# Two more pairs of an expert chunk multiplied in rounded parts, their differences taken by GpSimd

### What is the reference?

```python
t = t + _L0_ffn_ref(_ln_t(t), ...)
...
scores = jnp.einsum('bsd,de->bse', x, gate_w) + gate_b
probs = jax.nn.softmax(scores, axis=-1)
...
h = jax.nn.gelu(jnp.einsum('bsd,edh->ebsh', x, w1) + b1[:, None, None, :], approximate=False)
y = jnp.einsum('ebsh,ehd->ebsd', h, w2) + b2[:, None, None, :]
out = jnp.einsum('bse,ebsd->bsd', masked, y)
```

### What does the change do?

Pairs 2 and 3 leave `WHOLE` for a new group, `POOL_SPLIT`. TensorE multiplies them in three rounded parts, ScalarE runs a second GELU pass for each (its condition `n not in WHOLE` is unchanged), and GpSimd takes their differences, the first ahead of its wait for the normalisation's factors and the second between its normalisations of chunks one and two.

```diff
-WHOLE = (0, 1, 2, 3)
+WHOLE = (0, 1)
+POOL_SPLIT = (2, 3)
...
 def splits(n):
 
-    return sum(i not in WHOLE for i in range(n + 1))
+    return sum(i not in WHOLE + POOL_SPLIT for i in range(n + 1))
...
             pool.wait_ge(ln2_rstd, 1)
             normalise(2, x2t, normed2)
+            def split(n):
+                pool.wait_ge(gelu_done, n + 1)
+                pool.tensor_tensor(pair_of(h_lo, n), pair_of(hf, n), pair_of(h_hi, n).bitcast(F32),
+                                   ALU.subtract).then_inc(pool_split, 1)
+
+            split(2)
             pool.wait_ge(ln2_rstd, 2)
             for k in range(PH, NT):
+                if k == 2 * PH:
+                    split(3)
                 if owner2(k) == 2:
                     normalise(k, x2t, normed2)
...
             def split(n):
-                if n in WHOLE:
+                if n in WHOLE + POOL_SPLIT:
                     return
...
                 if n in WHOLE:
                     pe.wait_ge(gelu_done, n + 1)
+                elif n in POOL_SPLIT:
+                    pe.wait_ge(w_lo, 2 * E)
+                    pe.wait_ge(pool_split, n - POOL_SPLIT[0] + 1)
                 elif n < NB * NPAIR - 1:
                     pe.wait_ge(w_lo, 2 * E)
                     pe.wait_ge(h_split, splits(n))
```

More of the change, by code:

```diff
@@ L243, in build @@
         gb_in = [sem(f"gb_in{c}") for c in range(NB)]
-        l1_done, gelu_done, h_split, l2_done = (sem(n) for n in ("l1_done", "gelu_done", "h_split", "l2_done"))
+        l1_done, gelu_done, h_split, pool_split, l2_done = (
+            sem(n) for n in ("l1_done", "gelu_done", "h_split", "pool_split", "l2_done"))
         last_l1, last_gelu, last_split = sem("last_l1"), sem("last_gelu"), sem("last_split")
```

### What did one profiled run look like?

One profiled execution on the slowest core, in us unless ns is written; L12 is line 12 of the kernel. 1 busy time (PEld: TensorE's weight loads), 2 busy tenths in 40 slices (PEclk: granted clock), 3 DMA queues, 4 the chain that ended last, 5 costly groups with the idle time before them and its releaser, 6 DMA issues.

```text
span 130.1 us, 1863 instructions
## 1 busy us (share of the span) xinstructions
PE 123.1 (95%) x604; PEld 91.1 (70%) x605; DVE 107.7 (83%) x283; ACT 82.5 (63%) x127; POOL 31.1 (24%) x50
## 2 busy tenths in 40 slices
PE   6869999999999999999999999999999999999980
PEld 2235744667898877556788877867778877889950
DVE  4399949999677989999878599999977959696992
ACT  0453777966593247399697777765677667758710
POOL 8279529994008300290000000000000000000000
PEclk9999999999999999999999999999999999999999
DMA  4999900000000000000176999003000010001001
GB/s 101 264 268 208 224 9 0 5 0 0 0 3 0 5 0 3 0 0 0 26 213 153 255 246 250 7 0 99 14 5 0 0 57 0 0 0 57 3 5 57
DMA packets 4233, 8.24 MB, mean 63 GB/s; under 512 B 1950, under 2 KB 3310, under 8 KB 4128
## 3 DMA queue, kind: packets, MB, share of 16 engines
q1 hardware_dynamic: 3822, 7.68, 24.4%
q10 hardware_dynamic: 402, 0.45, 1.3%
HBM read 7.17 MB, written 0.96 MB: 62 GB/s over the span
## 4 chain that ended last, share of the span: by engine, by line
PE 65%; DVE 20%; issue 6%; ACT 5%; DMA 2%; DVEq 0%; ACTq 0%
PE psum L954 14%; PE psum L958 13%; PE psum L955 13%; PE psum L1008 7%; PE psum L1172 5%; DVE qkc L712 5%; PE psum L998 3%; DVE qkc L895 3%; PE psum L974 3%; DMA xte<-xt 2%; DVE vc L724 2%; DVE h_lo L877 2%; DVE xs L905 2%; DVE pooled L674 2%; PE psum L967 2%
## 5 line engine op out<-in xcount | busy, mean ns | idle before, releaser
L877 DVE TENSOR_TENSOR h_lo<-hf,h_hi 128x960 fp32r<-128x960 f32 (+1 forms) x25 | 27.8, 1115 | 9.2 <-ACT hf L531 8.3
L530 ACT ACTIVATE h_hi<-psum 128x960 fp32r<-128x960 f32 (+1 forms) x25 | 23.5, 940 | 17.0 <-PE psum L958 17.0
L531 ACT ACTIVATE hf<-psum 128x960 f32<-128x960 f32 (+1 forms) x29 | 27.1, 936 | 2.0 <-PE psum L958 2.0
L954 PE MATMUL psum<-xn_hi,w_hi 97*128 97x480 f32 (+1 forms) x60 | 23.6, 393 | 0.0
L958 PE MATMUL psum<-xn_lo,w_hi 97*128 97x480 f32 (+1 forms) x60 | 22.4, 374 | 0.0
L955 PE MATMUL psum<-xn_hi,w_lo 97*128 97x480 f32 (+1 forms) x60 | 22.3, 371 | 0.0
L954 PE MATMUL psum<-h_hi,w_hi 128*96 128x480 f32 (+1 forms) x52 | 19.4, 372 | 0.1
L955 PE MATMUL psum<-h_hi,w_lo 128*96 128x480 f32 (+1 forms) x52 | 19.2, 369 | 0.0
L958 PE MATMUL psum<-h_lo,w_hi 128*96 128x480 f32 (+1 forms) x52 | 19.2, 369 | 0.0
L954 PEld LDWEIGHTS psum<-xn_hi,w_hi 97*128 97x128 f32 x60 | 11.3, 188 | 2.7 <-issue 0.5
L1008 PE MATMUL psum<-xn,pars 97*96 97x480 f32 (+1 forms) x30 | 12.6, 555 | 0.3 <-ACT xn L407 0.3
(11 more groups left out here) (158 smaller groups left out, 183.2 us busy)
## 6 DMA issues: line engine op xcount, KB each, us to landing
gb<-gates SPq DMA_DIRECT2D x4, 720.0 KB, 7.0
xs<-x SPq DMA_DIRECT2D x1, 900.0 KB, 8.2
out<-xs SPq DMA_DIRECT2D x5, 180.0 KB, 2.0
xn<-gates SPq DMA_DIRECT2D x1, 720.0 KB, 13.3
w1s<-w SPq DMA_DIRECT2D x1, 576.0 KB
w2s<-w SPq DMA_DIRECT2D x1, 576.0 KB, 11.4
xte<-xt SPq DMA_DIRECT2D x2, 270.0 KB, 5.7
xte<-xt SPq DMA_DIRECT2D x2, 180.0 KB, 3.3
```

What stands on the lines that cost most here:

```text
L530: act.activation(pair_of(h_hi, n), src, ACT.Gelu)
L531: act.activation(pair_of(hf, n), src, ACT.Gelu).then_inc(gelu_done, 1)
L877: dve.tensor_tensor(pair_of(h_lo, n), pair_of(hf, n), pair_of(h_hi, n).bitcast(F32), ALU.subtract).then_inc(h_split, 1)
L954: pe.matmul(o, w_h, m_h, start=start, stop=False)
```

### What were the times without the change?

| what | value |
|---|---|
| median of 3 runs | 132.19 us |
| the profiled execution's own time | 132.14 us |
| its span in the trace | 130.1 us |
| PE, matmuls | 123.1 us busy (95%) |
| DVE | 107.7 us busy (83%) |
| ACT | 82.5 us busy (63%) |
| POOL | 31.1 us busy (24%) |
| granted TensorE clock | full in all 40 slices |

### What happened to the run time?

The kernel now needs 2.5% more time.

The kernel became slower: 135.55 us against 132.16 us (medians of six runs each), a ratio of 1.0252 with a 95% interval of 1.0234 to 1.0270, or 3.4 us. Two of each kernel's six executions ran at a lower mean TensorE clock and took longer (136.6 and 138.0 us before, 138.0 and 138.2 us after); the ratio is that of the other four. The span of the profiled execution grew from 130.1 to 133.7 us.

A forecast was written before the change was run, and what follows sets the result against it. The prediction took TensorE to set the time from 47 to 71 us: 0.62 us saved there, of which 0.2 us is left after overlapping waits for the gates and GpSimd's difference, giving 132.0 us, within 131.4 to 132.9 us.

The forecast's parts named there:

- TensorE bounds this stretch: From 47 to 71 us the chain of waits is nearly all matmuls; TensorE's gain or loss there reaches the end.
- A pair in parts saves TensorE 0.31 us: Whole pair 1.61 us to the next job, in parts 1.30; two pairs give back 0.62 us of TensorE.
- ScalarE's second pass: Free for the third pair; for the fourth, GELU ends about 58.15 us, tanh and gates up to 0.95 us later (61.7).
- GpSimd takes 2.3 us for a difference: GpSimd's 128x960 subtraction, estimated by scaling its own subtraction's time with columns: 2.3 us.
- The difference of the third pair: GpSimd's subtraction from 53.3 to 55.6 us, wanted by TensorE at 57.0 us, so in time.
- The difference of the fourth pair: GpSimd's subtraction from 58.15 to about 60.45 us, wanted at 60.0: TensorE waits 0.45 us, hidden with the gates' wait.
- The way to the other side: GpSimd takes 3.1 us, or it and VectorE slow each other at the gates; layer two 0.6 us later, kernel 132.8 us.
- Both sides of the sum: TensorE's savings against added waits, each under a microsecond; a move over 2% (2.6 us) hardly possible, slower 0.02.
- 0.2 us of the gain is left: Of TensorE's 0.62 us, 0.2 remains: fourth pair's layer two ends at 61.75 us; gates' transpose previously began at 61.93.

### Why was the prediction wrong?

The forecast was 132.0 us (131.4 to 132.9) with a chance of 0.02 for slower by over 2%; the kernel took 135.55 us.

The main cause of the loss: GpSimd's two subtractions of 128x960 (2.24 us each), for the third and the fourth pair (n = 2 and 3), stopped VectorE in the middle of short chains that ScalarE and TensorE were waiting for. One instruction of 120x16 (`rs_u`, in the chain of the normalisation's factors) took 2.10 us instead of 0.17, another of 120x80 (`gden`, in the chain of the gates) took 1.65 instead of 0.32, each ending with the subtraction. With both subtractions left out, and with them TensorE's wait for them (the third product then takes the rounded half, and the differences are missing), the changed kernel took 132.17 us, the time of before. With them put back on data that nobody uses or waits for, it took 135.5 to 136.9 us. The subtraction for the third pair alone gave 134.04 us, that for the fourth alone 133.45 us: 1.9 and 1.3 us over 132.17, against 3.4 for both. Between the gates and the end the loss stayed: their transpose on TensorE came 3.1 us later than before, and the profiled execution ended 3.5 us later.

With each subtraction replaced by two memsets of about the same total length the kernel took 132.5 to 133.5 us, with one execution at 137.5, and `rs_u` took 0.17 us again.

This is what the Trainium skill states in "SBUF — State Buffer", section "Who interferes with whom": VectorE's second pair of ports to SBUF (the memory on the chip that these engines work on) is GpSimd's only one, whoever starts first keeps it for the whole instruction, and a VectorE instruction with two SBUF inputs contends with a GpSimd instruction that reads SBUF, "not with one that only writes it". The traces can't show the ports, but they agree on who is held: `rs_u`, a `scalar_tensor_tensor` that takes one tile as both its inputs, took 2.10 us beside a subtraction that had started first and 0.17 us beside a memset. The same section says that a `tensor_scalar` can contend through its two-port mode, and asks there for no read on GpSimd's side: four of them took 1.78 us beside the memset against 1.04 without one. `gden`, held by the subtraction, is a `tensor_scalar` too.

Point by point:

- *TensorE bounds this stretch, and what it gains or loses reaches the end.* True of the trace of before, but with little in hand: the gates were ready 1.2 us ahead of their transpose. In the changed kernel the chain of waits runs through VectorE and ScalarE from 46 to 65 us.
- *A pair in parts saves TensorE 0.31 us.* Right: layer two of the third pair took 1.30 us, from 56.98 to 58.28 us, and 1.61 before.
- *ScalarE's second pass makes the tanh and the gates up to 0.95 us later.* Right, a little high: with both subtractions left out the tanh came 0.82 us and the gates 0.68 us later than before.
- *GpSimd takes 2.3 us for a difference.* It took 2.24.
- *The difference of the third pair runs from 53.3 to 55.6 us, is wanted at 57.0, and so costs nothing.* This is the step that failed. The difference was there in time (53.24 to 55.48 us), but it was judged only by who waits for its result. VectorE was in the chain of the normalisation's factors, and its held instruction made them 1.93 us late. ScalarE's normalisations and its GELU of the fourth pair followed, and TensorE stood idle for 1.19 us waiting for that GELU. Without the subtractions it didn't wait there.
- *The difference of the fourth pair costs TensorE a wait of 0.45 us, hidden behind the gates.* The wait was of that size (0.33 us with this subtraction alone, which ran from 58.20 to 60.45 us), but the same step failed: the gates were taken to be ready at 61.7 us, and the subtraction held their chain for another 1.3 us. With it alone TensorE waited 1.07 us more for the gates, until 63.14 us. The way to the other side named the interference of GpSimd and VectorE, but charged 0.6 us for it, for the gates' chain alone.
- *Both sides of the sum are under a microsecond, so a move of over 2% is hardly possible.* The sum had no term for the holds, 1.93 and 1.33 us.
- *0.2 us of the gain is left.* It isn't, even without any subtraction: the gates and two instructions of VectorE behind them came late by about as much as TensorE was early, and layer two of the fifth pair started at 63.34 us where it had started at 63.35.

Not the cause: TensorE's clock, which was granted at 0.78 from 60 to 65 us in the profiled execution. With the subtractions on unused data the clock there was 1.00 and the span 133.6 us, against 133.7. Nor TensorE's wait for the difference: there it waited for none. Other executions of the changed kernel at a mean clock of 1.000 and of 0.987 took 135.36 and 135.37 us.

The trace of before had a sign of it, in small: one of VectorE's steps towards the gates (`gdif`, 120x320, two inputs) took 0.60 us while GpSimd normalised, and 0.49 in the changed kernel with GpSimd idle; of eight instructions of one shape (`vc`, 96x288, two inputs) with a median of 0.51 us the last two ran while GpSimd subtracted, and one of them took 0.93, the other 0.51. Beside GpSimd's short instructions (0.5 to 0.9 us) such a hold is small; beside one of 2.24 us it isn't.

### What carries over to other kernels?

An elementwise instruction moved to GpSimd isn't free because GpSimd is idle: charge up to its whole length to whatever two-input or `tensor_scalar` work VectorE has in that stretch, and look at whether that is a chain of short, dependent instructions. Ask not only who waits for its result, but which instruction of VectorE will start while it runs, and who waits for that. And when an engine gets ahead, follow the gain beyond the next wait: here, with both subtractions left out, three short waits on VectorE's queue took all of it back.

### What did the runs show of the hardware?

- A hold may be far longer than the work held: beside a GpSimd subtraction of 2.24 us a VectorE instruction of 0.17 us took 2.10.
- It also goes the other way. In the run in which GpSimd only wrote, its normalisations (120x96, 0.46 us in the median) took up to 2.82 us while VectorE ran two-input instructions of 0.65 to 1.15 us back to back. Six in a row took 6.87 us, and 2.57 in the changed kernel, where VectorE ran the short instructions of the gates beside most of them. That VectorE held them is inferred from the overlap; it wasn't tried by itself.
- The fall of TensorE's clock behind its short waits (1.19 and 0.79 us idle in the profiled execution, then 0.50 of the clock from 64 to 66 us) seems not to come in every execution: others of the changed kernel had a mean clock of 1.000 and 0.987, with the same time. Only one of 0.987 was profiled.
- With the subtractions on unused data the executions fell into two levels, 135.5 to 135.7 us (mean clock 0.996 to 0.997) and 136.8 to 136.9 us (0.984 to 0.985); what tells them apart stays open, since only one of the lower level was profiled.
